# Graph network kernel: shorter signalling in the attention loop, backward one-hots built by ScalarE

**Profiler page.** How to read it: one execution, slowest core, us unless ns; L and a number is a source line. 1 busy time by engine, 2 the same in 40 slices (tenths; PEclk the granted TensorE clock), 3 DMA queues, 4 the chain that set the end, 5 groups by cost and what they waited for, 6 DMA issues and landing times. The chain is left out here.

```text
span 4539.8 us, 48626 instructions
## 1 busy us (share of the span) xinstructions
PE 3709.5 (82%) x11150; PEld 2100.9 (46%) x11150; DVE 2579.5 (57%) x5471; ACT 1279.1 (28%) x2543; POOL 2632.0 (58%) x2650
## 2 busy tenths in 40 slices
PE   6899899899999999978888888875566666666663
PEld 2444444355555555533333333333455555555552
DVE  7668666144444444454444444446377777776677
ACT  2553333222222222210000000002345554555452
POOL 1000000177777777777777777777676667666662
PEclk9999999899999999975555556557677777777776
DMA  6233233466666666663333333342444434444453
GB/s 196 108 141 146 109 140 133 175 201 207 203 206 203 207 203 207 202 114 102 101 101 102 99 101 102 101 95 50 135 122 118 117 113 121 118 119 112 121 114 89
DMA packets 244697, 618.94 MB, mean 136 GB/s; under 512 B 55093, under 2 KB 107465, under 8 KB 244546
## 3 DMA queue, kind: packets, MB, share of 16 engines
q0 software_dynamic: 119808, 330.72, 28.2%
q1 hardware_dynamic: 124738, 286.52, 17.5%
HBM read 388.98 MB, written 228.06 MB: 136 GB/s over the span
## 5 line engine op out<-in xcount | busy, mean ns | idle before, releaser
L521 POOL DMA_INDIRECT arena<-table,sidx x1664 | 1654.6, 994 | 1397.9 <-DMA table<-wreg 870.0
L820 PE MATMUL bank<-arena 128*128 128x257 f32 x3328 | 1364.0, 528 | 203.4 <-DMA arena<-table,sidx 111.7
L820 PEld LDWEIGHTS bank<-arena 128*128 128x128 f32 x3328 | 716.6, 243 | 953.9 <-issue 447.0
L811 PE MATMUL bank<-wreg,hT 128*128 128x512 f32 x1568 | 743.3, 596 | 9.8 <-ACT hT L635 9.8
L758 PE MATMUL bank<-wreg,hT 128*128 128x512 f32 x1568 | 703.5, 602 | 18.3 <-ACT wreg L582 17.8
L1227 DVE TENSOR_TENSOR arena<-arena,bank 128x257 f32 x832 | 352.1, 423 | 642.4 <-PE bank L820 580.1
L1227 DVE TENSOR_TENSOR wreg<-wreg,bank 128x257 f32 x832 | 352.1, 423 | 531.4 <-PE bank L820 485.5
L1364 DVE TENSOR_TENSOR arena<-arena,bank 128x264 f32 x832 | 356.4, 428 | 207.6 <-PE bank L904 98.2
L758 PEld LDWEIGHTS bank<-wreg,hT 128*128 128x128 f32 x1568 | 299.2, 194 | 356.8 <-issue 353.1
L641 ACT COPY wreg<-bank 128x512 f32<-128x512 f32 x392 | 229.8, 586 | 794.1 <-PE bank L811 794.1
L811 PEld LDWEIGHTS bank<-wreg,hT 128*128 128x128 f32 x1568 | 294.5, 190 | 235.5 <-issue 188.1
(11 more groups left out here) (190 smaller groups left out, 3223.9 us busy)
## 6 DMA issues: line engine op xcount, KB each, us to landing
table<-wreg SPq DMA_DIRECT2D x392, 512.0 KB, 3.1
arena<-table,sidx POOLq DMA_INDIRECT x1664, 2.8
wreg<-locd SPq DMA_DIRECT2D x52, 512.0 KB
hTd<-hT SPq DMA_DIRECT2D x49, 128.0 KB, 2.6
xin<-hTd SPq DMA_DIRECT2D x49, 128.0 KB, 3.0
xr<-in_x SPq DMA_DIRECT2D x6, 896.0 KB, 11.1
wreg<-segd SPq DMA_DIRECT2D x52, 96.5 KB
arena<-gtab,sidx POOLq DMA_INDIRECT x288, 2.8
```

Of the source, the lines that this page charges most:

```text
L521: pool.indirect_dma_start(rows[:, t % 16, 0:D], None, table[s], bass.IndirectOffsetOnAxis(sidx[s][:, t:t + 1], 0)).then_inc(gathered[t % 1 ...
L811: mm = nc.tensor.matmul(bank[g % 2][:, :], hT[:, 0, c, :], wrel[:, 2 * g:2 * g + 2, c, :], start=(c == 0), stop=(c == 1))
L820: nc.tensor.matmul(bank[4 + u % 4][:, 0:DA], oh[:, u, :], rows[:, u, 0:DA], start=True, stop=True).then_inc(agg_done, 1)
```

**Timings so far.**

| what | value |
|---|---|
| time, median of 3 | 4538.35 us |
| the profiled execution, and its span | 4541.64 us, 4539.8 us |
| busy: TensorE, VectorE, ScalarE, GpSimd | 3709.5, 2579.5, 1279.1, 2632.0 us |
| 2100 to 2700 us (backward): TensorE, VectorE, ScalarE, GpSimd busy | 524.54, 292.58, 0.00, 459.39 of 600 us |
| the same stretch: granted clock, gathers | 0.55, 462 |
| 3300 to 4300 us (attention): TensorE, VectorE, ScalarE, GpSimd busy | 685.77, 711.68, 508.04, 681.02 of 1000 us |
| the same stretch: granted clock, gathers | 0.76, 671 |
| 3200 to 4200 us: TensorE before L904 with no releaser in the profile ("issue") | 138.5 us, 39 times |

**Computes.**

```python
# layer 0: one message per edge and per direction, averaged over the edges of a node
h = relu(layernorm(x))
proj = einsum('ni,rio->rno', h, W)                   # 16 relations
m = proj[etypes, src_idx] + bias                     # gather by relation and node
m_dir = segment_sum(m / degree[dst_idx], dst_idx)    # forward, and backward with src and dst exchanged
x = x + 2 * h @ loop_weight + self_bias + m_forward + m_backward
# layer 1: attention with 8 heads of 32 features
h = (relu(layernorm(x)) @ W).reshape(N, 8, 32)
e = leaky_relu(a_src[src] + a_dst[dst], 0.2)
p = exp(e - segment_max(e, dst)[dst])
out = segment_sum(p / segment_sum(p, dst)[dst] * h[src], dst)
x = x + out.reshape(N, 256) + bias
```

**Patch.** In the backward direction of layer 0 ScalarE builds the one-hots, as the square of (column minus place) and then the relu of one minus twice that; VectorE only turns the places' sign once, into two buffers that are free then. In the attention loop an add's wait on the add before it is attached to the instruction; operations at the end of a chain increment the semaphore themselves; some waits of the helper are left out; VectorE reads the block numbers of a batch in fours and TensorE in eights.

```diff
+            def back_one_hots(g):
+                half = oh[:, (g % 2) * HALF:(g % 2 + 1) * HALF, :]
+                act.wait_ge(agg_done, RING + T + HALF * g - HALF)
+                for u in range(HALF):
+                    t = HALF * g + u
+                    nc.scalar.activation(half[:, u, :], iota_row[:, :], ACT.Square,
+                                         bias=back_minus_loc[t // 512][:, t % 512:t % 512 + 1]).then_inc(back_squares, 1)
+                act.wait_ge(back_squares, HALF * (g + 1))
+                nc.scalar.activation(half, half, ACT.Relu, bias=ones32[:, 0:1], scale=-2.0).then_inc(back_oh_ready, 1)
+            act.wait_ge(back_minus, 1)
+            for g in range(HALVES):
+                back_one_hots(g)
             act.wait_ge(accf_folded, 1)
             nc.scalar.memzero(acch).then_inc(acch_zero, 1)
...
-            def blocks_of(n):
-                return load_blocks(mybir.EngineType.PE, 0, n * 16, 16)
+            def blocks_of(n, q):
+                return list(load_blocks(mybir.EngineType.PE, 0, n * 16 + q * HALF, HALF))
...
-                blks = blocks_of(n + 2) if left > 2 else None
+                blks = blocks_of(n + 2, 0) if left > 2 else []
                 aggregate(n, r, 0)
                 if ahead:
                     turn_ends(n + 1)
                 aggregate(n, r, 1)
                 aggregate(n, r, 2)
+                if left > 2:
+                    blks += blocks_of(n + 2, 1)
...
-                    if not (last and h):
+                    if s == 0 and not (last and h):
                         one_hots(s, n + 1, oh[:, (1 - h) * HALF:(2 - h) * HALF, :])
...
-                link(V.tensor_tensor_scan(tile_max[:, ::-1], ..., ALU.add, ALU.max))
-                dve.sem_inc(tile_max_ready, 1)
+                V.tensor_tensor_scan(tile_max[:, ::-1], ..., ALU.add, ALU.max).then_inc(tile_max_ready, 1)
...
             def add(n, u, blk):
                 a = acch[:, bass.ds(blk * DH, DH)]
+                if u == 0:
+                    link.settle()
                 dve.wait_ge(summed, 48 + 16 * n + u + 1)
-                dve.wait_ge(added, 4 + 16 * n + u)
-                V.tensor_tensor(a, a, bank[4 + u % 4][:, 0:DH], ALU.add).then_inc(added, 1)
+                V.tensor_tensor(a, a, bank[4 + u % 4][:, 0:DH], ALU.add).wait_op(added, 4 + 16 * n + u, "sem-ge").then_inc(added, 1)
...
                 messages(n, r, 0)
-                blks = load_blocks(mybir.EngineType.DVE, 0, n * 16, 16)
+                blks = blocks_of(n, 0)
...
                 messages(n, r, 1)
+                blks += blocks_of(n, 1)
```

More of the change, by code:

```diff
@@ L253, in build @@
         bias_rows = sb("bias_rows", [P, 4, D], F32)
+        back_minus_loc = [v[:, :, :, :].rearrange("p a c n -> p (a c n)") if v is hT else v[:, :, :].rearrange("p a d -> p (a d)") for v in (hT, xh)]
         adst = wl[:, :, :].rearrange("p c o -> p (c o)")[:, 0:NB * H]
@@ L305, in build @@
         agg_done = sem("agg_done")
+        back_minus = sem("back_minus")
+        back_squares = sem("back_squares")
+        back_oh_ready = sem("back_oh_ready")
         acc_free = sem("acc_free")
@@ L816, in sum_tiles @@
                     if u % HALF == 0:
-                        pe.wait_ge(oh_ready, 2 * (k * IT2 + it) + u // HALF + 1)
+                        pe.wait_ge(back_oh_ready if k else oh_ready, 2 * it + u // HALF + 1)
                     pe.wait_ge(gathered[u], 16 * (k * IT2 + it + 1))
@@ L883, in turn_carried @@
             def turn_carried(n):
-                pe.wait_ge(carried, n + 1)
+                pe.wait_ge(carried, 2 * n + 2)
                 for j, v in enumerate((in_f, in_b)):
@@ L935, in _ @@
             pe.sem_inc(summed, 48)
-            blks = blocks_of(0)
+            blks = blocks_of(0, 0) + blocks_of(0, 1)
             for q in range(2):
@@ L942, in _ @@
             turn_max(0)
-            blks = blocks_of(1)
+            blks = blocks_of(1, 0) + blocks_of(1, 1)
             for q in range(2):
@@ L1198, in one_hots @@
                 V.tensor_tensor(slot, iota_row[:, :].unsqueeze(1).to_broadcast([P, HALF, P]), at, ALU.is_equal).then_inc(oh_ready, 1)
-            def blocks_of(s, t):
-                return load_blocks(mybir.EngineType.DVE, s, t)
             def degrees(s, total):
@@ L1217, in sum_tiles @@
                     n = 2 * it + h
-                    if not (last and h):
+                    if s == 0 and not (last and h):
                         one_hots(s, n + 1, oh[:, (1 - h) * HALF:(2 - h) * HALF, :])
-                    blks = blocks_of(s, n * HALF)
+                    blks = load_blocks(mybir.EngineType.DVE, s, n * HALF)
                     for u in range(HALF):
@@ L1237, in _ @@
             dve.wait_ge(accb_zero, 1)
-            one_hots(1, 0, oh[:, 0:HALF, :])
+            link(V.tensor_scalar(back_minus_loc[0], sloc[1][:, 0:512], -1.0, None, ALU.mult), wait=False)
+            link(V.tensor_scalar(back_minus_loc[1][:, 0:T - 512], sloc[1][:, 512:T], -1.0, None, ALU.mult))
+            dve.sem_inc(back_minus, 1)
             with dve.Fori(0, NB) as it:
@@ L1300, in maxima_of_tiles @@
                 link(V.tensor_tensor_scan(first_max, seg[:, r, 0:P], bank[0][:, 0:P], 0.0, ALU.add, ALU.max))
-                link(V.tensor_tensor_scan(tile_max[:, ::-1], seg[:, r, 1:P + 1][:, ::-1], first_max[:, ::-1], 0.0, ALU.add, ALU.max))
-                dve.sem_inc(tile_max_ready, 1)
+                V.tensor_tensor_scan(tile_max[:, ::-1], seg[:, r, 1:P + 1][:, ::-1], first_max[:, ::-1], 0.0, ALU.add, ALU.max).then_inc(tile_max_ready, 1)
             def carry(n, r):
@@ L1309, in carry @@
                 for to, run, j in ((in_f, run_f, 0), (in_b, run_b, 1)):
-                    link(V.tensor_tensor(to[0:1].rearrange("p (t h) -> p h t", h=H), by_tile(run)[:, :, j:j + 16], pen[:, :, j:j + 16], ALU.add), wait=j == 1)
-                dve.sem_inc(carried, 1)
-                link(V.tensor_copy(by_tile(ends_f)[:, :, 0:1], by_tile(run_f)[:, :, 16:17]))
+                    V.tensor_tensor(to[0:1].rearrange("p (t h) -> p h t", h=H), by_tile(run)[:, :, j:j + 16], pen[:, :, j:j + 16], ALU.add).then_inc(carried, 1)
+                link(V.tensor_copy(by_tile(ends_f)[:, :, 0:1], by_tile(run_f)[:, :, 16:17]), wait=False)
             def maxima_of_segments(n, r):
@@ L1316, in maxima_of_segments @@
                 link(V.scalar_tensor_tensor(seg_max, seg[:, r, P + 1:2 * P + 1], bank[1][:, 2 * P:2 * P + 1], tile_max, ALU.add, ALU.max))
-                link(V.scalar_tensor_tensor(seg_max, seg[:, r, 2 * P + 1:3 * P + 1], bank[1][:, 2 * P + 1:2 * P + 2], seg_max, ALU.add, ALU.max))
-                dve.sem_inc(seg_max_ready, 1)
+                V.scalar_tensor_tensor(seg_max, seg[:, r, 2 * P + 1:3 * P + 1], bank[1][:, 2 * P + 1:2 * P + 2], seg_max, ALU.add, ALU.max).then_inc(seg_max_ready, 1)
             def source_terms(n, r):
@@ L1322, in source_terms @@
                 link(V.tensor_tensor(by_head(zsrc), heads_of(r)[:, :, :, F_HEAD], by_head(look), ALU.add))
-                link(V.scalar_tensor_tensor(zsrc, zsrc, SLOPE, zsrc, ALU.mult, ALU.max))
+                link(V.scalar_tensor_tensor(zsrc, zsrc, SLOPE, zsrc, ALU.mult, ALU.max), wait=False)
             def scores(n):
@@ L1329, in scores @@
                 link(V.scalar_tensor_tensor(zmax, zmax, SLOPE, zmax, ALU.mult, ALU.max))
-                link(V.tensor_tensor(sc, zsrc, zmax, ALU.subtract))
-                dve.sem_inc(score_ready, 1)
+                V.tensor_tensor(sc, zsrc, zmax, ALU.subtract).then_inc(score_ready, 1)
             def score_of_begun(n):
                 o = old[0:1]
+                dve.wait_ge(carried, 2 * n + 2)
                 link(V.tensor_tensor(o, in_f[0:1, 0:H], look[0:1, 0:H], ALU.add))
                 link(V.scalar_tensor_tensor(o, o, SLOPE, o, ALU.mult, ALU.max))
-                link(V.tensor_tensor(o, o, zmax[0:1, 0:H], ALU.subtract))
-                dve.sem_inc(old_ready, 1)
+                V.tensor_tensor(o, o, zmax[0:1, 0:H], ALU.subtract).then_inc(old_ready, 1)
             def factor_less_one(n):
                 dve.wait_ge(old_weight, n + 1)
-                link(V.tensor_scalar(fac[0:1], fac[0:1], -1.0, None, ALU.add))
-                dve.sem_inc(fac_ready, 1)
+                V.tensor_scalar(fac[0:1], fac[0:1], -1.0, None, ALU.add).then_inc(fac_ready, 1)
             def apply_factor(n, blk):
@@ L1349, in apply_factor @@
                 dve.wait_ge(added, 4 + 16 * n)
-                link(V.scalar_tensor_tensor(a, bank[2][:, P:P + H].unsqueeze(2).to_broadcast([P, H, F1]), 1.0, a, ALU.add, ALU.mult))
+                link(V.scalar_tensor_tensor(a, bank[2][:, P:P + H].unsqueeze(2).to_broadcast([P, H, F1]), 1.0, a, ALU.add, ALU.mult), wait=False)
             def messages(n, r, q):
@@ L1360, in add, with blocks_of @@
                 a = acch[:, bass.ds(blk * DH, DH)]
+                if u == 0:
+                    link.settle()
                 dve.wait_ge(summed, 48 + 16 * n + u + 1)
```

(7 more changed lines are left out.)

**Estimate beforehand.** The prediction took GpSimd's gathers to bind the attention loop after the change, and to pace the backward sums; 4538 - 30 (backward) - 130 (attention loop) = 4378 us, 8 times in 10 between 4325 and 4445.

**Effect.** New time over old: 0.972, so faster.

The changed kernel takes 4410.48 us, the median of four runs (4409.84 to 4414.3), against 4538.07 us before: a ratio of 0.972, with a 95% interval of 0.9703 to 0.9737. The gain is 127.6 us.

The account below looks back on a forecast made before the run.

Parts of the forecast that it names:

- The backward stage: Backward sums: one-hots on ScalarE free a held gather, about 0.7 us in each of 52 iterations; 36 us at most, 30 taken.
- The attention loop: Attention loop: shorter exchange between VectorE and TensorE saves 2.5 us a batch, over 52 batches 130 us.
- Only 3.3 us can be had: Attention loop: GpSimd's gathers bind after the change, capping the gain at its 3.3 us a batch of waiting for TensorE.
- The bound: Attention loop: GpSimd's gathers bind, so of 3.5 us a batch only 3.3 can be had; 2.5 taken after new waits.
- The sum by parts: Attention loop: savings from reads, adds and signals make 3.5 us a batch before GpSimd's gathers bind.
- register reads in fours and eights: Attention loop: VectorE loses 2.0 us a batch reading sixteen registers; fours hide behind message products, eights halve TensorE's wait.
- the adds and the signals: Attention loop: an add's address ahead of its wait, and signals by the operation itself, estimated at another 1.5 us a batch.
- The strongest way to the other side: Backward stage: TensorE loses full-clock bursts, a tile takes 1.5 us instead of 1.3, adding 170 us; whole near 4580 us.

**Why the prediction was right, and where its steps failed.**

The forecast was 4378 us, with 4325 to 4445 as its range and 160 us as the gain; the kernel took 4410.5 us and gained 128. The main cause: GpSimd's gathers lost one disturbance in most iterations of the backward stage (33 us), and in the attention loop the operations' own signals (with the helper's waits left out) and the adds' attached wait, together, brought the exchange between VectorE and TensorE down to what the gathers allow (94 us).

**The backward stage, forecast 30 us: right.** The prediction said that the running one-hot comparison holds one gather in most iterations, worth 36 us at most, and that TensorE may keep some of it. With the one-hots moved and nothing else, the kernel took 4507.7 us against 4539.9, and the mean gather fell from 995 to 947 ns. With comparisons put back in halves, as work that nobody reads, 17 us of that stage returned, and gathers ended 0.8 us after a comparison again. TensorE kept next to nothing of it: it was busy for 524 of 600 us before and after, with 480 tiles instead of 462.

**The attention loop, forecast 2.5 us a batch and 130 us: right in kind, too large.** The prediction's end point was rightly named: after the change GpSimd's gathers bind. Two terms of that bound were mis-sized.
- "Only 3.3 us can be had" was the sum of GpSimd's waits that TensorE ended. These waits stand before 83 of the 671 gathers in 1000 us, and each holds the ordinary pause of 0.30 us, which stayed after the change: 25 us, 0.6 a batch. The real room was 2.7 us.
- The bound was taken with the gathers of before, at 1.02 us. The changed order moved the places at which gathers begin: about four a batch begin inside a message product of VectorE in both kernels, but before, 68 of 162 in 960 us began in its last 0.13 us, where nothing is lost, and after, 21 of 180. So products lengthened 153 gathers after, where it had been 87. The mean rose to 1.08 us, 16 times 0.06, or 1.0 us a batch. 2.7 less 1.0 leaves 1.7 us, which is what came in the middle of the loop: a batch went from 23.8 to 22.1 us. From the first gather of the loop to the end of the last, all 52 batches took 1224.8 us before and 1146.4 us after, 78.5 us less. The other 15.5 of the 94 us came behind the last gather, where the last batches are worked off, and were not taken apart.

That the products hold the gathers was measured: with the weights read from PSUM, products of the same 1.2 us lengthened none of the 180 gathers that began in one, a batch fell to 20.1 us and the kernel to 4315.6 us, 95 us below the change.

**The sum by parts failed.** Ahead of that bound the prediction added 2.0 us a batch for register reads in fours and eights and an estimated 1.5 us for the adds and the signals, as if each were on the path. Measured from 4507.7 us, the kernel with the backward part alone: adds alone 4506.5, signals alone 4526, reads alone 4597, reads and adds 4483, signals and adds 4422.6, all three 4410.5 us. No part of the loop's change gains alone; signals and adds together give 85 of the 97 us. The reads, the largest term of the forecast, are worth 12 us at the end and cost 90 us by themselves: with reads of sixteen put back into the changed kernel, TensorE again waits 3.6 us a batch for its own reads, and the time hardly moves. So the number of the forecast rests on the bound; that the parts reach it together was luck as far as their own sizes go.

The traces show what goes with this: TensorE's time for a batch of the same instructions. It is 16.7 us with the attention loop of before, 17.4 with the adds alone, 17.6 with the signals alone, 20.2 with the reads alone, and 15.4 with signals and adds or all three; the granted clock in the loop goes the other way, 0.75, 0.71, 0.72, 0.65 and 0.81. Where one part alone shortened a wait, the matmuls of a batch took longer, until signals and adds were short together. Whether the clock causes this or follows the order of the waits is not settled: with spare transposes in TensorE's waits the median came down by 51 of the reads' 90 us, but the waits were not filled, and the one profiled execution, the slowest of ten and only 8 us faster than without them, shows the clock at 0.70.

**The strongest way to the other side** was said to be TensorE's clock in the backward stage. That stage kept its clock (0.55 before, 0.59 after). The low clock turned up in the attention loop: the reads alone, at 0.65, made the kernel 1.3% slower than before.

**What to carry to other kernels.**

When two engines exchange work in a fixed order, do not add up the gaps of one of them: try the edits alone and in pairs, and read the granted clock beside each, because one edit that gains 12 us in company lost 90 us alone. When GpSimd's gathers are the next limit, subtract their ordinary pauses from the room that they seem to leave, and look where in a VectorE operation each gather begins: a change of order alone can move it from the end, where nothing is lost, into the middle. A VectorE operation on SBUF operands beside gathers can be made harmless by reading one operand from PSUM: here that was worth 95 us, three quarters as much as the whole change.

**What the runs showed of the hardware.**

A gather that begins inside one of these VectorE operations with all operands in SBUF is held until 0.81 to 0.83 us after the operation's end: a comparison, a product or a short multiply (40 of 44 gathers that began in one of 0.3 us, L1345 of the kernel after, were lengthened); behind a scan it is 0.75 to 0.76 us. Two places in an operation cost nothing. A gather itself lasts 0.95 us, so one that begins less than about 0.13 us before the operation's end shows nothing. And one that begins right at the operation's start runs undisturbed: of 78 gathers that began inside a comparison in 600 us of the backward stage before, 23 began at its end and 21 within its first 0.03 us, and these 44 took 0.94 to 0.95 us; the other 34 were lengthened. One short addition of SBUF operands (0.36 us, L1338 of the kernel after) lengthened none of the 31 gathers that began in it, most of them about 0.18 us before its end; why is not known. Adds with an operand in PSUM lengthened none of the 121 gathers that began in one in 600 us of the backward stage before.

TensorE's clock went to its low level (0.50, 1.2 GHz) for a whole dense stretch: with the reads alone TensorE was busy for all of 12 us from 3614 to 3626 us and the granted clock stayed at 0.50 to 0.51. The Trainium skill, "TensorE: Matmul & The Clock Gate", Part 1, says that the throttled state is the default and that activity releases it. In the kernel after, the clock stood at 0.50 from 3602 to 3604 us, while TensorE was busy throughout, and then rose to 1.00, which agrees; the 12 us of the other kernel, as busy by their records, differ from it, and there the measurement decides.
